# Expert feed-forward layers: output products of the gated values in three bf16 parts, and one pipeline over all eight sequences in place of a loop over pairs

### What is the reference?

```python
# L1 ffn (two layers of it): 3 units of 128 hidden columns, f32
a, g = jnp.split(h @ w1 + b1, 2, axis=-1)
x = x + (a * jax.nn.gelu(g, approximate=False)) @ w2 + b2
# L2 ffn: 32 experts of 64 columns (16 units of 128) and a shared one, weights in bf16
h = jax.nn.silu(jnp.einsum('ecd,edi->eci', xe, W1)) * jnp.einsum('ecd,edi->eci', xe, W3)
ye = jnp.einsum('eci,eid->ecd', h, W2)
yrows = ye[eid, posc] * gflat[:, None]
out = out + jax.nn.silu(X @ sw1.T) * (X @ sw3.T) @ sw2.T
# L3 ffn: 8 experts of 128 columns, f32
t1 = jnp.einsum('td,efd->tef', flat, mlp1_w) + mlp1_b
y = jnp.einsum('tei,edi->ted', _swiglu(t1, limit), mlp2_w) + mlp2_b
```

### Which lines change?

In the L2 layer the gated values are split into three bf16 parts: ScalarE casts them (`high`), GpSimd subtracts the cast from them (`left`), ScalarE casts the rest (`middle`), VectorE subtracts again (`low`). The output product becomes three bf16 products with bf16 weights, three steps behind the input products, and the ring of buffers has four places. The casts of the output weights to f32 fall away. For all kinds of experts the hardware loop is gone: one block runs over all eight sequences, with two PSUM banks for the output taken in turn.

```diff
-    LAG = 2 if swiglu else 1
-    NBUF = LAG + 1
+    split_out = kind == "silu"
+    LAG = 2 if swiglu else 1
+    OUT_LAG = 3 if split_out else LAG
+    NBUF = OUT_LAG + 1
...
 # TensorE, back(r, u)
-                    pe.wait_ge(gated_ready, n + 1)
-                    pe.matmul(ps_o[:, r, :], O, gated[0:m, n % NBUF, :], ...).then_inc(out_done, 1)
+                pe.wait_ge(lo_ready if split_out else gated_ready, n + 1)
+                if u == 0:
+                    at_least(pe, y_taken, r - 1)
+                if split_out:
+                    pe.matmul(ps_o[:, r % 2, :], O, hi[0:m, n % NBUF, :], start=(u == 0), stop=False)
+                    pe.matmul(ps_o[:, r % 2, :], O, mid[0:m, n % NBUF, :], start=False, stop=False)
+                    pe.matmul(ps_o[:, r % 2, :], O, lo[0:m, n % NBUF, :], start=False, stop=(u == NU - 1)).then_inc(out_done, 1)
...
-                steps = [(r, u) for r in range(2) for u in range(NU)]
+            steps = [(r, u) for r in range(NSEQ) for u in range(NU)]
...
 # ScalarE
+            def high(n, m):
+                act.wait_ge(gated_ready, n + 1)
+                at_least(act, out_done, n - NBUF + 1)
+                act.copy(hi[0:m, n % NBUF, :], gated[0:m, n % NBUF, :]).then_inc(hi_ready, 1)
+
+            def middle(n, m):
+                act.wait_ge(left_ready, n + 1)
+                act.copy(mid[0:m, n % NBUF, :], left[0:m, n % NBUF, :]).then_inc(mid_ready, 1)
...
                         act.activation(sg[0:m, n % NBUF, :], ps_a[0:m, n % 2, :], ACT.Silu).then_inc(sg_ready, 1)
                         act.drain().then_inc(a_taken, 1)
+                        if n >= 2:
+                            middle(n - 2, rows((n - 2) % NU))
+                        if n >= 1:
+                            high(n - 1, rows((n - 1) % NU))
...
 # GpSimd
+                for n in range(NSEQ * NU):
+                    m = rows(n % NU)
+                    pool.wait_ge(hi_ready, n + 1)
+                    at_least(pool, lo_ready, n - NBUF + 1)
+                    pool.tensor_tensor(left[0:m, n % NBUF, :], gated[0:m, n % NBUF, :], hi[0:m, n % NBUF, :], ALU.subtract).then_inc(left_ready, 1)
...
 # VectorE
+            def low(n, m):
+                dve.wait_ge(mid_ready, n + 1)
+                at_least(dve, out_done, n - NBUF + 1)
+                dve.tensor_tensor(lo[0:m, n % NBUF, :], left[0:m, n % NBUF, :], mid[0:m, n % NBUF, :], ALU.subtract).then_inc(lo_ready, 1)
+
+            for i in range(len(steps) + OUT_LAG + 1):
+                if 0 <= i - LAG < len(steps):
+                    back(*steps[i - LAG])
+                if split_out and 0 <= i - 2 < len(steps):
+                    low(i - 2, rows(steps[i - 2][1]))
+                done = i - (OUT_LAG + 1 if split_out else LAG)
+                if 0 <= done < len(steps) and steps[done][1] == NU - 1:
+                    finish(dve, steps[done][0])
+                if i < len(steps):
+                    front(*steps[i])
...
-        with nc.Fori(0, NSEQ // 2) as i:
-            with nc.Block() as block:
-                section(block, 2 * i)
-            clear(nc, ph2.sems)
...
 # l2_ffn: the output weights are loaded as bf16 and used so
-                    pool.tensor_copy(wo[:], raw[:])
-                act.copy(s2[:], raws[0:P // 2, 1, :])
```

More of the change, by code:

```diff
@@ L1761, in experts @@
                                  "out_done", "y_ready", "y_taken"))
[L1763 to L1788, removed]
-                    pe.wait_ge(gated_ready, n + 1)
[L1790 to L1797, removed]
-                steps = [(r, u) for r in range(2) for u in range(NU)]
[L1800 to L1832, removed]
-                else:
[L1834 to L1838, removed]
@@ new lines, in experts, with _, product, front @@
+        if split_out:
+            hi, mid, lo = (ph2.sb(n, [P, NBUF, SEQ], BF16) for n in ("hi", "mid", "lo"))
+            left = ph2.sb("left", [P, NBUF, SEQ])
+            hi_ready, left_ready, mid_ready, lo_ready = (ph2.sem(n) for n in ("hi_ready", "left_ready", "mid_ready", "lo_ready"))
+        ctx.callback(clear, nc, ph2.sems)
+        block = ctx.enter_context(nc.Block())
+        @block.tensor
+        def _(pe):
+            def product(out, weights, r):
+                if xparts is None:
+                    return pe.matmul(out, weights, cols(xnT, r), start=True, stop=True)
+                for q in range(3):
+                    mm = pe.matmul(out, weights, cols(xparts[:, q, :], r), start=(q == 0), stop=(q == 2))
+                return mm
+            def front(r, u):
+                n, m = r * NU + u, rows(u)
+                at_least(pe, a_taken, n - 1)
+                A, B = (wa[:, u, :], wb[:, u, :]) if u < U else (shared[0][:], shared[1][:])
+                product(ps_a[0:m, n % 2, :], A, r).then_inc(a_ready, 1)
+                at_least(pe, b_taken, n - 1)
+                product(ps_b[0:m, n % 2, :], B, r).then_inc(b_ready, 1)
+            def gates_of(r, u):
+                n = r * NU + u
+                at_least(pe, gated_ready, n - 1)
+                if u < U and gates:
+                    pe.matmul(ps_g[:, n % 2, :], sel[:, u, :], cols(parts, r), start=True, stop=True).then_inc(g_ready, 1)
+            def back(r, u):
+                n, m = r * NU + u, rows(u)
+                pe.wait_ge(lo_ready if split_out else gated_ready, n + 1)
+                if u == 0:
+                    at_least(pe, y_taken, r - 1)
+                O = wo[:, u, :] if u < U else shared[2][:]
+                more = b_out is not None
+                if split_out:
+                    pe.matmul(ps_o[:, r % 2, :], O, hi[0:m, n % NBUF, :], start=(u == 0), stop=False)
+                    pe.matmul(ps_o[:, r % 2, :], O, mid[0:m, n % NBUF, :], start=False, stop=False)
+                    pe.matmul(ps_o[:, r % 2, :], O, lo[0:m, n % NBUF, :], start=False, stop=(u == NU - 1)).then_inc(out_done, 1)
+                else:
+                    pe.matmul(ps_o[:, r % 2, :], O, gated[0:m, n % NBUF, :], start=(u == 0), stop=(u == NU - 1 and not more)).then_inc(out_done, 1)
+                if u == NU - 1:
+                    if more:
+                        for q in range(3):
+                            pe.matmul(ps_o[:, r % 2, :], b_out[:, q, :], cols(parts, r), start=False, stop=(q == 2))
+                    pe.drain().then_inc(y_ready, 1)
+            steps = [(r, u) for r in range(NSEQ) for u in range(NU)]
+            for i in range(len(steps) + OUT_LAG):
+                if i < len(steps):
+                    front(*steps[i])
+                if 0 <= i - LAG + 1 < len(steps):
+                    gates_of(*steps[i - LAG + 1])
+                if i >= OUT_LAG:
+                    back(*steps[i - OUT_LAG])
@@ new lines, in _ @@
+        @block.scalar
+        def _(act):
+            def high(n, m):
[5 more added lines that the diff above has]
+                act.copy(mid[0:m, n % NBUF, :], left[0:m, n % NBUF, :]).then_inc(mid_ready, 1)
+            for r in range(NSEQ):
+                for u in range(NU):
@@ L1839, in front @@
                     n, m = r * NU + u, rows(u)
                     if swiglu:
[L1841 to L1866, removed]
-                    else:
[L1868 to L1877, removed]
-                    at_least(dve, out_done, n - LAG)
-                    dve.tensor_tensor(gated[:, n % NBUF, :], lt[:, n % NBUF, :], ps_g[:, n % 2, :], ALU.mult).then_inc(gated_ready, 1)
@@ L1881, in _ @@
[L1881 to L1886, removed]
-                    if i < len(steps):
-                        front(*steps[i])
-        with nc.Fori(0, NSEQ // 2) as i:
-            with nc.Block() as block:
-                section(block, 2 * i)
-            clear(nc, ph2.sems)
+                        act.wait_ge(a_ready, n + 1)
@@ new lines, in _ @@
+                        at_least(act, a_taken, n - LAG)
+                        act.activation(sg[:, n % NBUF, :], ps_a[:, n % 2, :], ACT.Sigmoid, scale=ALPHA, bias=b_sig[:, u:u + 1]).then_inc(sg_ready, 1)
+                    elif kind == "geglu":
+                        act.wait_ge(b_ready, n + 1)
+                        at_least(act, gated_ready, n - 1)
+                        act.activation(sg[:, n % NBUF, :], ps_b[:, n % 2, :], ACT.Gelu, bias=b_lin[:, u:u + 1]).then_inc(sg_ready, 1)
+                        act.drain().then_inc(b_taken, 1)
+                    else:
+                        act.wait_ge(a_ready, n + 1)
+                        at_least(act, pr_ready, n - 1)
+                        act.activation(sg[0:m, n % NBUF, :], ps_a[0:m, n % 2, :], ACT.Silu).then_inc(sg_ready, 1)
+                        act.drain().then_inc(a_taken, 1)
+                        if n >= 2:
+                            middle(n - 2, rows((n - 2) % NU))
+                        if n >= 1:
+                            high(n - 1, rows((n - 1) % NU))
@@ new lines, in _ @@
+            if split_out:
+                middle(NSEQ * NU - 2, rows(NU - 2))
```

(81 more changed lines are left out.)

### Where does the old version spend its time?

One profiled execution on the slowest core, in us unless ns is written; L12 is line 12 of the kernel. 1 busy time (PEld: TensorE's weight loads), 2 busy tenths in 40 slices (PEclk: granted clock), 3 DMA queues, 4 the chain that ended last, 5 costly groups with the idle time before them and its releaser, 6 DMA issues. The chain is left out here.

```text
span 3477.5 us, 47705 instructions
## 1 busy us (share of the span) xinstructions
PE 2786.8 (80%) x15660; PEld 1346.8 (39%) x15660; DVE 2001.0 (58%) x3761; ACT 1731.0 (50%) x3809; POOL 1173.0 (34%) x1150
## 2 busy tenths in 40 slices
PE   8788843588887788877888877659999798987788
PEld 4488811222222445442444533434444122222433
DVE  4664378377762565633566623555555588881687
ACT  6517466435556566642666633322222167777222
POOL 0150333333422888820888710250000623301000
PEclk9998966758878899988999988969999589998899
DMA  1140000132211000000000000000000222110000
GB/s 40 38 82 9 4 0 0 37 56 57 57 30 49 1 2 2 2 1 0 1 2 1 2 0 6 1 28 1 0 0 11 55 57 55 41 20 24 0 0 24
DMA packets 90155, 69.00 MB, mean 20 GB/s; under 512 B 43000, under 2 KB 84624, under 8 KB 89584
## 3 DMA queue, kind: packets, MB, share of 16 engines
q1 hardware_dynamic: 87920, 63.92, 8.6%
q10 hardware_dynamic: 2016, 2.36, 0.3%
HBM read 46.85 MB, written 19.40 MB: 19 GB/s over the span
## 5 line engine op out<-in xcount | busy, mean ns | idle before, releaser
L1359 DVE TENSOR_REDUCE l3a_mx<-l3a_psa 128x1 f32<-128x512 f32 x512 | 320.5, 684 | 79.8 <-PE l3a_psa L1169 76.2
L1287 ACT ACTIVATE l3a_pt<-l3a_pss 128x512 f32<-128x512 f32 x512 | 270.4, 601 | 92.2 <-PE l3a_pss L1179 88.3
L1356 DVE CUSTOM_DVE_ANT_0 l1a_psa<-l1a_psa,l1a_maskw 128x384 f32<-128x384 f32 (+3 forms) x512 | 238.7, 520 | 108.5 <-PE l1a_psa L1169 106.4
L2221 PE MATMUL l1l_psm<-l1w_w,l1l_h 128*128 128x512 f32 x512 | 261.7, 636 | 24.3 <-POOLq L2438 22.9
L1287 ACT ACTIVATE l1a_pt<-l1a_pss 128x256 f32<-128x256 f32 (+3 forms) x512 | 189.9, 446 | 158.4 <-PE l1a_pss L1179 155.4
L2323 ACT ACTIVATE l1l_p<-l1l_pss,l1l_bias,l1l_rn 128x128 f32<-128x128 f32 x512 | 227.5, 454 | 34.9 <-DVE l1l_bias L2392 16.9
L1825 ACT ACTIVATE l2fx_sg<-l2fx_psa 128x512 f32<-128x512 f32 (+1 forms) x136 | 81.1, 597 | 239.3 <-PE l2fx_psa L1770 239.3
L2457 POOL TENSOR_TENSOR l1l_turnable<-l1l_prod 128x256 f32<-128x256 f32 x256 | 180.2, 725 | 30.8 <-issue 30.3
L2445 POOL TENSOR_TENSOR l1l_rn<-l1l_ss,l1l_half 128x16 f32<-128x16 f32 x64 | 187.1, 2924 | 9.7 <-issue 9.1
L2372 DVE TENSOR_REDUCE l1l_ss<-l1l_sq 128x8 f32<-128x512 f32 x128 | 87.5, 686 | 157.1 <-ACT l1l_sq L2306 156.7
L2382 DVE TENSOR_TENSOR l1l_prod<-l1l_psm,l1l_tables 128x1024 f32<-128x1024 f32 x128 | 156.7, 1224 | 15.8 <-issue 12.7
(11 more groups left out here) (536 smaller groups left out, 6277.4 us busy)
## 6 DMA issues: line engine op xcount, KB each, us to landing
l1a_qst<-l1a_scratch SPq DMA_DIRECT2D x96, 64.0 KB
l3a_qst<-l3a_scratch SPq DMA_DIRECT2D x96, 64.0 KB
l1a_scratch<-l1a_parts SPq DMA_DIRECT2D x7, 768.0 KB, 3.5
l1a_kst<-l1a_scratch SPq DMA_DIRECT2D x84, 64.0 KB
l3a_scratch<-l3a_parts SPq DMA_DIRECT2D x7, 768.0 KB, 3.4
l3a_kst<-l3a_scratch SPq DMA_DIRECT2D x84, 64.0 KB
l0t_w<-in_L_attn_toeplitz SPq DMA_DIRECT2D x32, 80.0 KB, 2.1
load_x<-in_L_attn_hidden_states SPq DMA_DIRECT2D x8, 256.0 KB, 5.5
```

The source lines that it names most:

```text
L1287: act.activation(pt[:, n % NPT, g, q_from(kt):SEQ], ps_s[:, (n * G + g) % RING, q_from(kt):SEQ], ACT.Exp, scale=SCALE).then_inc(exped, 1)
L1356: dve.tensor_tensor_reduce(ps_a[:, (n * G + g) % RING, 0:wd], ps_a[:, (n * G + g) % RING, 0:wd], maskw[:, SEQ - wd:], 1.0, -3e38, ALU.add, ...
L1359: dve.tensor_reduce(of, ps_a[:, (n * G + g) % RING, 0:wd], AX.X, ALU.max).then_inc(a_taken, 1)
L2221: mm = pe.matmul(ps, h[:, b % 2, first:first + P], w[:, part * INNER:(part + 1) * INNER], start=True, stop=True)
```

### How long did it take before?

| | before |
|---|---|
| median of 3 launches | 3475.86 us (3470.15 to 3489.67) |
| profiled execution | 3479.19 us, span 3477.5 us |
| PE busy | 2786.8 us (80%) |
| DVE busy | 2001.0 us (58%) |
| ACT busy | 1731.0 us (50%) |
| POOL busy | 1173.0 us (34%) |
| L1 ffn, experts of the first layer (24 steps) | first input product at 1548.1, last addition to x starts at 1632.2 us |
| L1 ffn, experts of the second layer (24 steps) | 2051.2 to 2137.5 us |
| L2 ffn, experts (136 steps) | 2345.1 to 2685.1 us |
| L3 ffn, experts (64 steps) | 3244.2 to 3464.8 us |

### Did it help?

Faster: a run takes 1.5% less time than it did.

| | before | after |
|---|---|---|
| median of 4 launches each, same chip | 3473.01 us (3469.95 to 3489.67) | 3426.64 us (3414.76 to 3432.82) |
| ratio | | 0.9853, 95% interval 0.981 to 0.9895 |
| span of the profiled execution | 3477.5 us | 3427.7 us |
| first experts of L1, first product to last addition | 84.1 us | 68.3 us |
| second experts of L1 | 86.3 us | 67.4 us |

The kernel is 46 us faster, the forecast was 39 us. Each stage in the table runs from the start of its first input product to the start of its last addition to x. The four differences are 15.8, 18.9, 2.3 and 11.2 us, 48.2 us of the 49.8 us between the two spans. Almost nothing of it is in L2, the only layer in which the arithmetic was changed.

A forecast was written before the change was run, and what follows sets the result against it. The prediction took TensorE to pace L2 before and a ring of high, left and middle after. From 3476 us, 63 less for pass ends plus 25 for the ring gave about 3437 us, 8 in 10 between 3402 and 3472.

The forecast's parts named there:

- TensorE's saving in L2 would not appear: L2 experts: TensorE alone would fall from 2.37 to about 2.15 us a step, but a new ring hides that gain.
- The ring's length: L2 step: high, left and middle, 2.33 us, plus some 0.2 us hops and contention: 2.5 to 2.6 us, some 25 us more.
- The strongest way to the other side: L2: GpSimd and VectorE slow each other, left 1.6 us and more, step 3.0 us, 86 us more; 3499 us; slower by over 0.5%: 0.09.
- The end of the passes in L1: Both L1 expert stages: about 5.5 us of a 21.1 us pass is boundary cost; three boundaries in two layers give 31 us.
- The end of the passes in L2: L2 stage: a quarter, some 86 us, against 34 steps, 80.6 us; three boundaries of 5.5 us save 16 us.
- In L3: L3 experts: a pass is 55 us, VectorE binds; an estimated 5 to 6 us a boundary saves 16 us.

### Why was the prediction right?

**What the change did.** Replacing four passes, each of which emptied the pipeline of all engines, by one pipeline over all eight sequences made the kernel faster. With this alone and the output products left in f32 the kernel took 3415 us, against 3427 us for the whole change and 3474 us for the kernel before. Splitting the gated values in three parts gave nothing: it cost 4.1 us in the L2 stage beside the single pipeline, and with the split alone and the passes kept the kernel took 3507 us.

**TensorE's saving in L2 would not appear: right.** TensorE needs 2.16 us a step with ten bf16 products, by their spacing of 0.216 us, in place of 2.37. I said that the order on ScalarE (silu, middle, high) would tie a cast, GpSimd's subtraction and the next cast into a ring, since the high part of a step is cast only behind the middle part of the step before. The steps took 2.40 to 2.41 us, with high to left 0.69, left to middle 1.19 and middle to high 0.52 us. A run bears it out: with high cast ahead of middle, and the last subtraction and the output product one step later, the same instructions took 2.17 us a step, the L2 stage 300.6 us in place of 337.7, and the kernel 3379 us. It changed order and lag together; the order is named as the cause because in the changed kernel the three links follow one another without slack.

**The ring's length: over-sized.** I added 0.2 us for hops and contention and came to 2.5 to 2.6 us a step, 25 us over the stage. The hops are there (0.08 us from ScalarE to GpSimd, 0.03 us back), but the two casts overlap by 0.10 us, and GpSimd's subtraction took 1.16 us beside a busy VectorE, no more than elsewhere. The split cost 4.1 us in the L2 stage, 337.7 against 333.6 us without it, and on balance it comes from the longer filling: the first addition to x came 51.0 us into the stage, 7.3 us later than without the split, of which the last sequence gave 1.9 us back. Between additions a sequence was even 0.2 us shorter: its 17 steps took some 0.5 us more (2.40 for 2.37 us), but the addition one step later no longer makes VectorE wait.

**The strongest way to the other side: did not come.** A subtraction on GpSimd of 1.6 us or more would have made the kernel slower. In the ring's order the subtractions of GpSimd and VectorE barely meet. With the ring cut they do, and there it is VectorE's that grows, from 0.69 to 0.82 us, while GpSimd's median stays at 1.16 us.

**The end of the passes in L1: right in size.** I took the part of a pass above its steps, 5.5 us, for the price of a boundary: 31 us in two layers (three boundaries in each make 33 us; the sum was slightly wrong). The stages shrank by 15.8 and 18.9 us, 34.7 us together. The slow products behind each barrier are in it.

**The end of the passes in L2: over-sized, and this step failed.** I forecast 16 us from the same rule (a quarter of the stage is 85.0 us and not 86, which would have made it 13); with the pipeline alone the stage went from 340.0 to 333.6 us. What a pass takes above its steps has two parts. One, at the turn of every sequence, has VectorE waiting 2.93 us for the finished sum before it takes up the next step, and TensorE then waiting for VectorE. It costs 1.34 us a sequence and stays. Only the other part goes, 1.9 us a pair. The split's cost was over-sized by 21 us and this gain by 10, so the two errors partly cancelled, and that the sum came so close is in part luck.

**In L3: somewhat over-sized.** Forecast 16 us, measured 11.2, and 13.6 and 14.3 us in two further kernels with the same single pipeline in L3; the 2 to 3 us between them lie at the stage's start and end, where in the changed kernel the granted clock fell to 0.66 and 0.74. VectorE sets the pace there, and at the turns it waits for the sum as well: a pair went from 55.3 us to 51.1.

**What a pass's end consists of.** With the four passes written out and the barriers kept the kernel took 3457 us: of the 59 us that the single pipeline gains, 17 came with writing the passes out, 42 with no longer emptying and filling the pipeline. The 17 us (9 to 25 by the interval) are not the loop alone, since TensorE's clock falls at other restarts. Where it behaved alike in both kernels, the additions across a boundary lie 0.8 to 1.1 us closer with the passes written out (43.97 against 44.81 to 45.03 us in L2, 30.18 against 30.94 in L3, 13.52 against 14.42 in the second L1 experts). My estimate from this is 10 to 13 us for twelve boundaries. Most of the rest is in the first L1 experts, where the clock fell at every restart before (granted 0.66 and 0.70 in the 5 us behind the first two) and at none with the passes written out (1.00). I had reckoned with slow first products, but not with how they vary between places that are alike: one such fall cost 1.5 us, and why it comes at one restart and not at the next stays open.

### What carries over to other kernels?

Before splitting work over engines, write down the order on each engine and follow the waits round until they come back to the same engine: the length of that ring is the pace, however idle each engine is. Here ScalarE was busy for 67% of the stage and GpSimd for 47%, and two exchanged calls with one step more of lag, and the buffer for it, took 37 us out of a stage of 338. For a loop that empties a pipeline, measure from one result to the next across the boundary and within a pass; only the difference goes away with the loop, and a turn that waits for its sum stays, unless that wait is put a step later. Look at the clock on both sides of such a comparison, since a fall of 1.5 us can hide a gain of 1 us.

### What did the runs show of the hardware?

In the kernel before, the activation tables were loaded once a pass; with the passes written out, or in one pipeline, once a stage (4 loads of 1283 ns against 1 in L2). The page "ScalarE: Activation LUTs" of the Trainium skill, section "What ACT_TABLE_LOAD costs", gives 1283 ns for the load too. In L1 the load set no pace: it ended at 1570.77 us, and the activation waited for slow products until 1573.53. In L2 it did: there the activation starts as the load ends, 1.26 us after the first product, and with the passes written out and no load it starts 0.63 us after it. The rows are from the timeline of the kernel before, behind a barrier in the first L1 experts and then in L2.

```profile
1569.49 1.28 ACT L1820 ACT_TABLE_LOAD   x1 [3.85 <-PEq L51]
...
1571.58 1.91 PE L1768 MATMUL l1g0x_psb<-l1g_ht,l1w_wb 128*128 x2
...
1573.53 0.69 ACT L1820 ACTIVATE l1g0x_sg<-l1g0x_psb,l1w_b_g 128x512 f32<-128x512 f32 x1 [2.76 <-PE l1g0x_psb L1768]
...
2431.47 1.28 ACT L1825 ACT_TABLE_LOAD   x1 [4.29 <-PEq L51]
2431.50 0.82 PE L1770 MATMUL l2fx_psa<-l2f_xparts,l2f_wa 128*128 x3 [2.19 <-PEq L51]
...
2432.76 0.60 ACT L1825 ACTIVATE l2fx_sg<-l2fx_psa 128x512 f32<-128x512 f32 x1
```

The other is the meeting of VectorE and GpSimd. These rows (count, ns min/median/max) are from the kernel in which high is cast ahead of middle, at 2.17 us a step:

```profile
L1867 POOL TENSOR_TENSOR l2fx_left<-l2fx_gated,l2fx_hi x136: 1150/1158/1597, 2305.9 to 2597.8; 128x512 f32<-128x512 f32 x128, 64x512 f32<-64x512 f32 x8
...
L1924 DVE TENSOR_TENSOR l2fx_lo<-l2fx_left,l2fx_mid x136: 683/822/1421, 2308.2 to 2600.0; 128x512 bf16<-128x512 f32 x128, 64x512 bf16<-64x512 f32 x8
```

GpSimd's median is the same as in the changed kernel; VectorE's grew from 0.69 us. By how much it grows depends on how long the two overlap. Three steps of this kernel, from its timeline:

```profile
2590.05 1.16 POOL L1867 TENSOR_TENSOR l2fx_left<-l2fx_gated,l2fx_hi 128x512 f32<-128x512 f32 x1 [1.00 <-ACT l2fx_hi L1828]
2591.09 0.68 DVE L1924 TENSOR_TENSOR l2fx_lo<-l2fx_left,l2fx_mid 128x512 bf16<-128x512 f32 x1
...
2352.02 1.16 POOL L1867 TENSOR_TENSOR l2fx_left<-l2fx_gated,l2fx_hi 128x512 f32<-128x512 f32 x1 [1.00 <-ACT l2fx_hi L1828]
2352.91 0.82 DVE L1924 TENSOR_TENSOR l2fx_lo<-l2fx_left,l2fx_mid 128x512 bf16<-128x512 f32 x1
...
2586.01 1.16 POOL L1867 TENSOR_TENSOR l2fx_left<-l2fx_gated,l2fx_hi 128x512 f32<-128x512 f32 x1 [1.30 <-ACT l2fx_hi L1828]
2586.61 1.12 DVE L1924 TENSOR_TENSOR l2fx_lo<-l2fx_left,l2fx_mid 128x512 bf16<-128x512 f32 x1
```

VectorE started 0.12, 0.27 and 0.56 us before GpSimd's end and took 0.68, 0.82 and 1.12 us. So it ended 0.55 to 0.56 us after GpSimd in each, and past an overlap of about 0.14 us every further overlap is added to its time in full. In the changed kernel VectorE's subtraction starts first and GpSimd's 0.57 us later; they overlap by 0.12 us, and neither grows. The Trainium skill, page "SBUF — State Buffer", section "SBUF: two separate sides", says that VectorE's instruction with two inputs from that memory and a GpSimd instruction that reads from it share a pair of ports, that the one that starts first keeps it for its whole instruction, and that the other waits. The later one's growth fits that; that it is the port, no run here isolates.
